# Attention output and normalised y transposed by DMAs in place of TensorE, in an eight-core transformer layer

### Which function is being tuned?

```python
qkv = x @ W_qkv                          # 1024 -> 3072
# rotary on q and k; each window of 128 queries sees its own and the previous 128 keys
sim = einsum('bhwid,bhwjd->bhwij', bq, bk);  attn = softmax(where(mask, -max, sim))
out = einsum('bhwij,bhwjd->bhwid', attn, bv) @ W_out
x = layernorm(x + out)                   # "y" in the kernel
h = silu(x @ wg.T) * (x @ wu.T)          # hidden 3072
x = layernorm(x + h @ wd.T)
```

### Which lines change?

For tiles 1 to 7, windows 0 to 2 are no longer transposed by TensorE. SyncE's queue issues two transposing DMAs for the attention output of each (128 x 512 f16 each, one per half of the heads, straight to `attn_fm`) and one for its y (128 x 1024 bf16, straight to `y_fm`). The ScalarE copies and the PSUM banks of those transposes go. The output projection of window w stands at the end of step 2w+3 in place of 2w+2, and the residual, the normalisation and their ScalarE parts move with it. A turn of the attention output waits for the output projection of the window before, which reads the same `attn_fm`; the value normalisation waits for the turn before it writes `attn_tm` again. Window 3 of each tile, and the whole of tile 0, keep TensorE's transposes. In the last tile window 2's projection stands ahead of step 7's down projection.

```diff
+            def turn_attn(t, w, half):
+                e.wait_ge(G["nrm"], 8 * t + 2 * w + half + 1)
+                if w and half == 0:
+                    e.wait_ge(G["o_mm"], 8 * t + 2 * w)
+                e.dma_start(out=afm3[:, 4 * half:4 * half + 4, :], in_=attn_tm[:, half * 512:(half + 1) * 512],
+                            transpose=True).then_inc(G[f"at_turn{half}"], 16)
+
+            def turn_y(t, w):
+                e.wait_ge(G["y"], 4 * t + w + 1)
+                e.dma_start(out=y3[:, :, w * 128:(w + 1) * 128], in_=y_tm[:, w * 1024:(w + 1) * 1024],
+                            transpose=True).then_inc(G["y_turn"], 16)
...
                 if t:
-                    for w in range(WPT):
-                        store(t - 1, w)
+                    turn_attn(t, 0, 0)
+                    turn_attn(t, 0, 1)
+                    store(t - 1, 0)
+                    turn_attn(t, 1, 0)
+                    turn_attn(t, 1, 1)
+                    store(t - 1, 1)
+                    turn_y(t, 0)
+                    turn_attn(t, 2, 0)
+                    turn_attn(t, 2, 1)
+                    store(t - 1, 2)
+                    turn_y(t, 1)
+                    if nxt:
+                        store(t - 1, 3)
+                    turn_y(t, 2)
+                    if not nxt:
+                        store(t - 1, 3)
...
             def outp(t, w):
-                e.wait_ge(G["t_ev"], 4 * t + w + 1)
...
+                else:
+                    e.wait_ge(G["at_turn0"], 16 * (3 * (t - 1) + w + 1))
+                    e.wait_ge(G["at_turn1"], 16 * (3 * (t - 1) + w + 1))
...
                 if hc == 0 or w0:
-                    e.wait_ge(G["ty_ev"], 4 * t + w1)
+                    if t:
+                        e.wait_ge(G["y_turn"], 48 * t)
+                    if w1 == WPT:
+                        e.wait_ge(G["ty_ev"], ty_count(t))
...
                     scores(t, 2 * p + 1)
-                    if p % 2 == 0:
-                        w = (p - 2) // 2
+                    if p == 7 and t == NT - 1:
+                        outp(t, 2)
                         d_bank_free(t, p)
-                        down(prev, p, 0, HC // 2)
-                        transp(t, w)
-                        down(prev, p, HC // 2, HC)
-                        outp(t, w)
-                    else:
-                        d_bank_free(t, p)
-                        if p == 7 and t == NT - 1:
-                            down(prev, p, 0, 14)
-                            continue
-                        down(prev, p, 0, HC)
-                        if p >= 3:
-                            y_transp(t, (p - 3) // 2)
+                        down(prev, p, 0, 14)
+                        continue
+                    d_bank_free(t, p)
+                    down(prev, p, 0, HC)
+                    if p >= 3 and p % 2 == 1:
+                        outp(t, (p - 3) // 2)
...
                 half = p % 2
+                if t and p >= 2:
+
+                    e.wait_ge(G[f"at_turn{half}"], 16 * (3 * (t - 1) + p // 2))
...
-                    if p >= 3 and p % 2 == 1:
-                        res_1(t, (p - 3) // 2, 1)
+                    if p % 2 == 0 and p >= 4:
+                        res_1(t, (p - 4) // 2, 1)
                     if p:
                         norm_p(t, p - 1)
```

More of the change, by code:

```diff
@@ L56, with o_bank @@
 D_BANK = [6, 7, 6, 7, 6, 7, 6, 7]
-O_BANK = [[7, 6], [7, 6], [7, 6], [6, 7]]
+def o_bank(t, w, half):
+    if w < 3 and t == 0 or w == 2 and t == NT - 1:
+        return 7 - half
+    return 6 + half
 def bank_of(t, i):
@@ L173, in build_core_program @@
                  "qk_mm", "v_mm", "s_mm", "pv_mm", "t_mm", "o_mm", "ty_mm", "g_mm", "u_mm", "d_mm",
-                 "qk_ev", "v_ev", "exp", "t_ev", "ty_ev", "silu", "ln1", "rstd1", "ln2", "rstd2",
+                 "qk_ev", "v_ev", "exp", "t_ev", "ty_ev", "y_turn", "at_turn0", "at_turn1", "silu", "ln1", "rstd1", "ln2", "rstd2",
                  "rope_c", "rope_s", "rope", "mask", "rec", "nrm", "r1", "bn1", "ag1", "y", "h",
@@ L244, in build_core_program @@
         q3 = q_sb.ap().rearrange("p (c n) -> p c n", c=DC)
+        afm3 = attn_fm.ap().rearrange("p (c n) -> p c n", c=DC)
         y3 = y_fm.ap().rearrange("p (c n) -> p c n", c=DC)
@@ L250, in build_core_program @@
         tr16_0 = [sc.ap().bitcast(F16)[:, 1024:2048], sc.ap().bitcast(F16)[:, 2048:3072]]
[L252 to L261, removed]
+        trbf = pvb.ap().bitcast(BF16)[:, 1024:2048]
+        trbf0 = sc.ap().bitcast(BF16)[:, 3072:4096]
+        ty_bank = lambda t, w: trbf if t or w == 3 else trbf0
+        ty_count = lambda t: 4 + t
+        t_count = ty_count
         cosb = cs[:, 0:TILE].unsqueeze(1).broadcast_to([128, 2, TILE])
@@ L420, in d_bank_free @@
                     return
[L421 to L426, removed]
+                if p == 2 or p == 3:
+                    e.wait_ge(G["r2"], 8 * (t - 1) + p - 1)
+                elif p >= 4:
+                    e.wait_ge(G["r1"], 8 * t + p - 3 + (1 if p == 7 and t == NT - 1 else 0))
             def transp(t, w):
@@ L439, in outp @@
             def outp(t, w):
-                e.wait_ge(G["t_ev"], 4 * t + w + 1)
-                if t == 0 and w == 0:
-                    e.wait_ge(G["wo"], 16 * 8)
+                if t == 0:
+                    e.wait_ge(G["t_ev"], w + 1)
+                    if w == 0:
+                        e.wait_ge(G["wo"], 16 * 8)
+                elif w == 3:
+                    e.wait_ge(G["t_ev"], t_count(t))
+                else:
+                    e.wait_ge(G["at_turn0"], 16 * (3 * (t - 1) + w + 1))
+                    e.wait_ge(G["at_turn1"], 16 * (3 * (t - 1) + w + 1))
                 for half in range(2):
@@ L449, in outp @@
                             e.wait_ge(G["r1"], 2 * w - 1 + half if w < 3 else 6 - half)
[L450 to L457, removed]
+                    elif w == 3 and t == NT - 1:
+                        e.wait_ge(G["r2"] if half else G["r1"], 8 * t if half else 8 * t + 6)
+                    elif w == 3:
+                        e.wait_ge(G["r1"], 8 * t + 5 + half)
+                    else:
+                        e.wait_ge(G["r2"], 8 * (t - 1) + 2 * w + 3 + half - (1 if w == 2 and t == NT - 1 else 0))
                     for f in range(DC):
-                        mm = e.matmul(out=bank(O_BANK[w][half]), lhsT=attn_fm[:, f * 128:(f + 1) * 128],
+                        mm = e.matmul(out=bank(o_bank(t, w, half)), lhsT=attn_fm[:, f * 128:(f + 1) * 128],
                                       rhs=wo[:, f * 1024 + half * 512:f * 1024 + (half + 1) * 512],
@@ L554, in on_tensor @@
                     if p:
-                        if p >= 3 and p % 2 == 1:
-                            e.wait_ge(G["t_ev"], 4 * t + (p - 3) // 2 + 1)
                         pv(t, p - 1)
@@ L585, in on_tensor @@
                     transp(t, 3)
-                    y_transp(t, 2)
                     down(prev, 7, 19, HC)
@@ L640, in t_out @@
             def t_out(t, w):
-                e.wait_ge(G["t_mm"], 4 * t + w + 1)
+                e.wait_ge(G["t_mm"], w + 1 if t == 0 else t_count(t))
                 e.copy(out=attn_fm[:], in_=tr16 if t else tr16_0[w % 2]).then_inc(G["t_ev"], 1)
             def ty_out(t, w):
-                e.wait_ge(G["ty_mm"], 4 * t + w + 1)
+                e.wait_ge(G["ty_mm"], ty_count(t) if w == 3 else w + 1)
                 e.copy(out=y3[:, :, w * 128:(w + 1) * 128],
@@ L717, in on_scalar @@
                     if p % 2 == 0 and p >= 2:
[L718 to L724, removed]
+                        rstd_2(t - 1, (p - 2) // 2)
+                    if p % 2 == 0 and p >= 4:
+                        rstd_1(t, (p - 4) // 2)
                 if nxt:
                     rstd_2(t - 1, 3)
+                rstd_1(t, 2)
+                if nxt:
                     qkv_out(t + 1, ORDER[0])
                 t_out(t, 3)
-                if not nxt:
-                    ty_out(t, 2)
                 if nxt:
@@ L809, in res_1 @@
                 hs = slice(half * 512, (half + 1) * 512)
-                if t == 0 and w and half == 0:
+                if n and half == 0:
                     e.wait_ge(G["y"], n)
                 e.wait_ge(G["o_mm"], 2 * n + half + 1)
-                e.tensor_tensor(out=r1[:, hs], in0=bank(O_BANK[w][half]), in1=xw[:, hs],
+                e.tensor_tensor(out=r1[:, hs], in0=bank(o_bank(t, w, half)), in1=xw[:, hs],
                                 op=ALU.add).then_inc(G["r1"], 1)
@@ L925, in on_vector @@
                         carry()
-                    if p % 2 == 0 and p >= 2 and t:
+                    if p % 2 == 0 and p >= 2:
                         final(t - 1, (p - 2) // 2)
-                    if p >= 3 and p % 2 == 1:
-                        y_norm(t, (p - 3) // 2)
+                    if p % 2 == 0 and p >= 4:
+                        y_norm(t, (p - 4) // 2)
                     if nxt or p < 7:
                         res_2(t - 1, p)
```

(8 more changed lines are left out.)

### What does the profiler show before the change?

One profiled execution on the slowest core, in us unless ns is written; L12 is line 12 of the kernel. 1 busy time (PEld: TensorE's weight loads), 2 busy tenths in 40 slices (PEclk: granted clock), 3 DMA queues, 4 the chain that ended last, 5 costly groups with the idle time before them and its releaser, 6 DMA issues.

```text
span 1586.2 us, 24636 instructions; the slowest of 8 cores (1582.1 to 1586.2 us)
## 1 busy us (share of the span) xinstructions
PE 1546.5 (97%) x9200; PEld 741.0 (47%) x9200; DVE 623.8 (39%) x1037; ACT 503.9 (32%) x721; POOL 212.9 (13%) x398
## 2 busy tenths in 40 slices
PE   6899999999999999999999999999999999999998
PEld 2444445444454444544445444554445544455443
DVE  0763136432373224632246322562226523265113
ACT  1542234322343223432234322433224422243110
POOL 7002110111101111011110111101110011110000
PEclk9999999999999999999999999999999999999999
DMA  9999982498915988169871797627975289726551
GB/s 152 203 197 149 148 135 71 76 176 148 149 45 94 174 152 134 39 119 172 142 126 46 130 171 139 114 62 126 174 138 100 61 145 168 126 49 122 89 95 53
DMA packets 81364, 194.69 MB, mean 123 GB/s; under 512 B 11488, under 2 KB 19808, under 8 KB 81248
## 3 DMA queue, kind: packets, MB, share of 16 engines
q0 software_dynamic: 62624, 157.31, 63.5%
q1 hardware_dynamic: 18624, 35.81, 6.3%
HBM read 316.81 MB, written 16.78 MB: 210 GB/s over the span
## 4 chain that ended last, share of the span: by engine, by line
PE 91%; DMA 3%; DVE 2%; ACT 1%; issue 1%; POOL 0%; another core or an unknown queue 0%; DVEq 0%; ACTq 0%; POOLq 0%
PE sc L499 40%; PE dn L408 21%; PE dn L459 7%; PE dn L321 6%; PE pvb L321 5%; PE dn L328 3%; PE pvb L328 2%; DMA gu<-wgu_d 2%; PE sc L369 2%; PE sc L321 2%; DMA wv<-wv_d 1%; PE pvb L388 1%; ACT y_fm L646 1%; PE pvb L435 1%; PE sc L328 1%
## 5 line engine op out<-in xcount | busy, mean ns | idle before, releaser
L499 PE MATMUL sc<-y_fm,gu 128*128 128x512 bf16 (+2 forms) x2800 | 617.5, 377 | 3.1 <-DMA gu<-wgu_d 3.0
L499 PEld LDWEIGHTS sc<-y_fm,gu 128*128 128x128 bf16 x2800 | 272.2, 98 | 329.6 <-issue 6.4
L854 DVE TENSOR_TENSOR h_sb<-pt,sc 128x512 bf16<-128x512 bf16 x191 | 131.4, 688 | 646.9 <-PE sc L499 593.1
L408 PE MATMUL dn<-wd,h_sb 128*128 128x512 bf16 x1536 | 346.2, 379 | 2.9 <-ACT y_fm L646 2.9
L672 ACT ACTIVATE pt<-sc,consts 128x512 bf16<-128x512 f32 x191 | 131.3, 688 | 325.3 <-PE sc L499 325.2
L408 PEld LDWEIGHTS dn<-wd,h_sb 128*128 128x128 bf16 x1536 | 144.3, 98 | 171.1 <-issue 4.9
L637 ACT ACTIVATE pt<-sc,consts 128x1024 f16<-128x1024 f32 x112 | 129.8, 1203 | 169.3 <-PE sc L369 169.2
L993 POOL DMA_DIRECT2D gu<-wgu_d x174 | 92.0, 529 | 671.9 <-PE sc L499 631.6
L459 PE MATMUL dn<-wo,attn_fm 128*128 128x512 f16 x512 | 115.7, 379 | 1.8 <-DMA wo<-wo_d 1.4
L835 DVE SCALAR_TENSOR_TENSOR r<-dn,consts,y_tm 128x512 f32<-128x512 f32 x64 | 48.1, 751 | 129.1 <-PE dn L408 129.1
L980 POOL DMA_DIRECT2D qk<-wqk_d x96 | 51.3, 539 | 265.1 <-PE sc L321 185.6
(11 more groups left out here) (154 smaller groups left out, 1178.1 us busy)
## 6 DMA issues: line engine op xcount, KB each, us to landing
gu<-wgu_d POOLq DMA_DIRECT2D x174, 512.0 KB, 7.1
qk<-wqk_d POOLq DMA_DIRECT2D x96, 256.0 KB, 7.4
out_tm<-r SPq DMA_DIRECT2D x32, 512.0 KB, 2.6
rotb<-qraw SPq DMA_DIRECT2D x224, 64.0 KB, 5.7
xt<-x_tm POOLq DMA_DIRECT2D x30, 256.0 KB, 7.0
x<-x_fm POOLq DMA_DIRECT2D x14, 512.0 KB, 13.4
wd<-wgu_d POOLq DMA_DIRECT2D x12, 512.0 KB, 71.7
wd<-wd_d POOLq DMA_DIRECT2D x24, 256.0 KB, 10.5
```

Source lines behind the costliest of these rows:

```text
L408: mm = e.matmul(out=bank(D_BANK[p]), lhsT=h_sb[:, hc * TILE + w * 128:hc * TILE + (w + 1) * 128], rhs=wd[:, hc * 1024 + half * 512:hc * 10 ...
L499: mm = e.matmul(out=bank(b0 + part)[:, w0 * 128:w1 * 128], lhsT=wt[:, part * 1024 + dc * 128:part * 1024 + (dc + 1) * 128], rhs=y_fm[:, dc ...
L854: e.tensor_tensor(out=h_sb[:, hc * TILE:(hc + 1) * TILE], in0=a_sb[hc % 2], in1=bank(gu_bank(t, hc) + 1), op=ALU.mult).then_inc(G["h"], 1)
```

### What were the times without the change?

| | |
|---|---|
| time, median of 3 runs | 1589.86 us |
| profiled execution | 1587.69 us, span of its slowest core 1586.2 us |
| spans of the eight cores | 1582.1 to 1586.2 us |
| granted TensorE clock | 0.997 to 0.998 on all cores |
| TensorE (PE) busy | 1546.5 us, 97% of the span |
| VectorE (DVE) busy | 623.8 us, 39% |
| ScalarE (ACT) busy | 503.9 us, 32% |
| SyncE's DMA queue | 35.81 MB, 6.3% of 16 DMA engines |
| GpSimd's DMA queue | 157.31 MB, 63.5% of 16 DMA engines |

### What was expected?

TensorE, busy for 97% of the span, was taken to bound the kernel: 18.7 us of transposes and 3 us of copy waits saved, 22 us in all, less a few microseconds back in the last tile, gave 1569 us, range 1560 to 1606.

### Did it help?

Change in run time: +0.22%.

The changed kernel takes 1591.6 us (median) against 1588.24 us of the kernel before beside it: a ratio of 1.0022, 95% interval 1.0015 to 1.003. It is 0.2% slower, although TensorE has 336 transposes fewer.

What follows compares the result with a forecast made beforehand.

Steps and rivals of the forecast that it cites:

- What the transposes are worth: Windows 0 to 2 of seven tiles: TensorE saves 18.7 us of transposes and about 3 us of copy waits, 22 us in all.
- the landing of the turns in the last tile: Last tile, window 2's early projection: a few microseconds given back; elsewhere the turns lie off TensorE if they land in time.
- the 10 us that the forecast gave a second half: Ahead of an output projection: some 12.6 us to turn both halves of the attention output, about 10 for the second.
- a landing time from other DMAs of the same queue: SyncE's queue: DMAs landed in 2.6 us (512 KB) and 5.7 us (small ones), so two or three in a row fit.
- ScalarE was put aside as 32% busy: ScalarE: the copies taken off it are worth nothing by themselves, since it is 32% busy.
- The slower case that was named: Halves in sequence, 8 us per 128 KB: 21 projections wait 3.5 us each, about 1641 us; slower by over 2%: chance 0.16.

### Why was the prediction wrong?

The forecast was 1569 us: 1589.86 us before, less 22 us that TensorE saves, and about 1 us given back. The change measured 1591.6 us against 1588.24.

**What the transposes are worth was right.** 18.7 us of transposes and 3 us of waits for copies were forecast. With the two losses told below edited away (the six loads held back, ScalarE's instructions reordered), the kernel took 1564.26 us against 1587.74 us, 23.5 us less (ratio 0.9854, 0.9833 to 0.9875). The 1.5 us above the forecast go with a term that it did not have: TensorE waited seven times for the normalised values ahead of window 3's transposes before, 2.3 us in all, and in the changed kernel once, 0.2 us. That was not tried by itself.

**The step that failed is the landing of the turns in the last tile.** The forecast held that the turns lie off TensorE if they land in time, and priced the last tile, where window 2's projection stands early, at "a few microseconds back". The main cause of the measured time is one collision there, 17 us in place of these few: the turn of the second half of window 2's attention output was issued at 1417.5 us, just as GpSimd issued six 512 KB weight loads, which filled the DMA engines for some 20 us (busy share 1.03 to 1.07). It landed after 19.6 us; the first half, issued 3 us earlier, took 2.4 us. The projection was 4.4 us away when that turn was issued, in place of the 10 us that the forecast gave a second half, but a landing in 2.4 us would have met even this. TensorE waited 15.4 us (12.8 to 15.4 us on the eight cores), and then worked at half clock for a while, 1.8 us more. With the six loads alone held until the last turn of y had landed, the wait was gone and the median span of cores 4 to 7 fell from 1587.7 to 1571.2 us.

The forecast took a landing time from other DMAs of the same queue, by their medians over the whole run, 2.6 and 5.7 us. The median of the attention output's turns is indeed 4.2 us. What was missing are the stretches where it does not hold. The trace before had the one that mattered: six loads issued from 1423.5 us on, behind the residual of window 1, DMA engines full, TensorE busy throughout because it needed no DMA there. The turns of window 2 wait for the projection of window 1, so that turns and loads came together on every core. A turn has to be priced by the DMA traffic of the stretch in which it will run.

**A whole term was missing: the order of ScalarE's work.** ScalarE was put aside as 32% busy. But the change moves window 2's residual and standard deviation behind step 7, and there the standard deviation stands in ScalarE's order ahead of the copy of window 3's attention output, which kept TensorE's path. It waits 3.9 us for VectorE, and TensorE waits 1.4 to 1.8 us behind it in each of seven tiles, 10.4 us in all. With these instructions moved behind that copy and nothing else changed, the waits came to 0.3 us and the median span of cores 4 to 7 fell by 9.7 us.

**The slower case that was named did not come.** It had every turn slow (8 us for 128 KB, one after the other, 21 waits of 3.5 us). Of the 42 turns of the attention output 12 were that slow or nearly so: those of window 0 in tiles 1 to 6, which are issued behind the loads for the next tile and landed after 7.6 to 14.5 us. But window 0's projection stands some 16 us behind its first turn, and 20 of the 21 projections of windows 0 to 2 waited 0.2 us at most for a turn. One of them did wait 0.2 us, so that the forecast held there with nothing to spare.

The sum closes within 1 us: 23.5 us gained and 15.4 + 1.8 + 10.4 = 27.6 us lost make 4.1 us more, and the medians show 3.4 us more.

### What carries over to other kernels?

Work moved from a busy engine to DMAs inherits every burst on the DMA engines that nobody waited for till now: look through the whole run for stretches in which the engines are full, the last tile above all, where the loads are scheduled otherwise, and move the burst or the transfer. And when a step is moved later, read every in-order engine's stream anew: a short instruction with a late operand, placed ahead of a copy that the bottleneck needs, holds that copy back, however idle its engine is on average (here 1.4 to 1.8 us per tile on an engine that is busy for 29% of the span).

### What did the runs show of the hardware?

Here a small turn issued beside a burst of loads took as long as the large transfers. In the last tile of the changed kernel the turn of 128 KB landed after 19.6 us, the 512 KB store behind it after 21.7 us, and the six 512 KB loads after 10.7 us (median of the first two) and 19.2 us (median of the other four). The same holds more mildly where window 0's turns follow the next tile's input and weight loads: the two issued from 613 us on landed in 9.9 us (median of the two), those of windows 1 and 2 of the same tile in 4.0 and 4.8 us. The issue itself was held too: the turn of y at 1420.30 occupied SyncE for 17.54 us, against 1.6 us of the same turn at 654.45.

The turns are also dear in DMA time. On DMA engines that were otherwise idle, one turn of the attention output, 0.13 MB, took 10.3% of the 6.3 us from 1378 to 1384.3 in the changed kernel, that is 0.65 us of all 16 engines; such a turn and one 512 KB store together took 27.5% of the 7 us from 1385 to 1392, 1.93 us, which leaves some 1.3 us for the store. By this estimate a turn moves about 200 GB/s and a store about 400. Over the whole run SyncE's queue rose from 35.81 to 46.82 MB and its share of the engines from 6.3 to 12.2%; part of that rise can be the crowding itself, since GpSimd's share rose from 63.5 to 65.6% with the same 157.31 MB. The page's count of packets under 512 bytes rose with the turns, from 11488 to 56512. Whether the small packets are the reason was not tried.
